# A transposed copy of x, norms applied behind the products, and the last recurrent layer's input added by VectorE

## The edit

The host hands over a transposed copy of x beside x; SyncE loads it into `xT`, and the q, k and v products read it directly. The mean's part is taken out of the weights once, at the start (their column means are subtracted), and the factor 1/sqrt(variance) is applied by those who read the products: ScalarE's relu and v copy, VectorE's elu. ScalarE has a new pass `em` (exp minus 1), so that the elu can take the factor in the same instruction. In the same way the second norm's factor goes behind the ffn product (`a_x3`), and `a_t3` transposes `x2` itself. For the last recurrent layer VectorE adds the layer's input to the scan's result in SBUF (`m_res`), and `m_turn` has one transpose there instead of two accumulating ones. The table of times is new for all pieces.

```diff
+APART_FROM = PER_SEQ - 1 * DIRS
...
+            def move_in_t(s, q):
+                sp.dma_start(xT[:, :, :], dram(xt_v, s, q)).then_inc(ld_t[q].sem, 16)
...
+            def load_t(s, q):
...
+                sp.wait_ge(A["pv"].sem, A["pv"].at(s, NT * q - 1))
+                sp.wait_ge(A["qk"].sem, A["qk"].at(s, NT * q - 1))
+                move_in_t(s, q)
...
-            def a_xn(s, j):
-                i = j % NT
-
-                act.wait_ge(A["rs1"].sem, A["rs1"].at(s, j // NT))
-                act.wait_ge(A["t1"].sem, A["t1"].at(s, j - 2))
-                nc.scalar.activation(xn[:, j % 2], xa[:, j], ACT.Identity, scale=a_rs[:, 0, i:i + 1],
-                                     bias=a_rs[:, 1, i:i + 1]).then_inc(A["xn"].sem, 1)
-
-            def a_t1(s, j):
-                act.wait_ge(A["t1"].sem, A["t1"].at(s, j))
-                act.wait_ge(A["pv"].sem, A["pv"].at(s, j - 1))
-                act.wait_ge(A["qk"].sem, A["qk"].at(s, j - 1))
-                nc.scalar.activation(xnT[:, :, :], product["t1"].rearrange("p (c t) -> p c t", c=C), ACT.Copy)\
-                    .then_inc(A["e1"].sem, 1)
...
-                nc.scalar.activation(em[:, :], a0[:, :], ACT.Relu, scale=-1.0).then_inc(A["relu"].sem, 1)
+                nc.scalar.activation(em[:, :], a0[:, :], ACT.Relu, scale=a_rs[:, q, 1, i:i + 1]).then_inc(A["relu"].sem, 1)
...
+            def a_em(s, j):
+                act.wait_ge(A["exp"].sem, A["exp"].at(s, j))
+                nc.scalar.activation(em[:, :], em[:, :], ACT.Copy, bias=-1.0).then_inc(A["em"].sem, 1)
...
-            def a_n2(s, j):
-                act.wait_ge(A["rs2"].sem, A["rs2"].at(s, j))
-                act.wait_ge(A["t3"].sem, A["t3"].at(s, j - 1))
-                nc.scalar.activation(n2[:, :], x2[:, j % 2], ACT.Identity, scale=b_rs[:, 0, 0:1],
-                                     bias=b_rs[:, 0, 1:2]).then_inc(A["n2"].sem, 1)
...
-                nc.vector.scalar_tensor_tensor(qk[:, :], em[:, :], 1.0, a0[:, :], ALU.subtract, ALU.max)\
+                nc.vector.scalar_tensor_tensor(qk[:, :], a0[:, :], a_rs[:, q, 0, i:i + 1], em[:, :], ALU.mult, ALU.max)\
                     .then_inc(A["elu"].sem, 1)
...
-                nc.vector.tensor_tensor(xm[:, j], x2[:, j % 2], product["ffn"], ALU.add).then_inc(A["x3"].sem, 1)
+                dve.wait_ge(A["rs2"].sem, A["rs2"].at(s, j))
+                nc.vector.scalar_tensor_tensor(xm[:, j], product["ffn"], b_rs[:, 0, 0:1], x2[:, j % 2], ALU.mult, ALU.add)\
+                    .then_inc(A["x3"].sem, 1)
...
+            def m_res(s, arg):
+                q, v = arg
+                if v < APART_FROM:
+                    return
+                dve.wait_ge(U[q]["scan"].sem, U[q]["scan"].at(s, C * v + C - 1))
+                nc.vector.tensor_tensor(gh[:, v % 2], gh[:, v % 2], hs[:, DIRS * q + v % DIRS], ALU.add)\
+                    .then_inc(U[q]["res"].sem, 1)
...
-            def a_t1(s, j):
-                pe.wait_ge(A["xn"].sem, A["xn"].at(s, j))
-                transpose_tile("t1", xn[:, j % 2], s, j, A["e1"])
-
             def a_qk(s, j):
-                pe.wait_ge(A["e1"].sem, A["e1"].at(s, j))
+                q, i = divmod(j, NT)
+                pe.wait_ge(ld_t[q].sem, ld_t[q].at(s, 0))
                 free_for("qk", s, j, A["elu"])
-                tile_product(a0[:, :], [xnT[:, c] for c in range(C)], [wqkv[:, c, 0:2 * D] for c in range(C)], A["qk"])
+                tile_product(a0[:, :], [xT[:, c, i * P:(i + 1) * P] for c in range(C)], [wqkv[:, c, 0:2 * D] for c in range(C)], A["qk"])
...
-                pe.wait_ge(A["n2"].sem, A["n2"].at(s, j))
-                transpose_tile("t3", n2, s, j, A["e3"])
+                pe.wait_ge(A["x2"].sem, A["x2"].at(s, j))
+                transpose_tile("t3", x2[:, j % 2], s, j, A["e3"])
...
-                pe.wait_ge(U[q]["scan"].sem, U[q]["scan"].at(s, C * v + C - 1))
-                terms = (gh[:, v % 2], hs[:, DIRS * q + v % DIRS])[:1 if v < DIRS else 2]
+                if v < APART_FROM:
+                    pe.wait_ge(U[q]["scan"].sem, U[q]["scan"].at(s, C * v + C - 1))
+                else:
+                    pe.wait_ge(U[q]["res"].sem, U[q]["res"].at(s, v - APART_FROM))
+                terms = (gh[:, v % 2], hs[:, DIRS * q + v % DIRS])[:2 if DIRS <= v < APART_FROM else 1]
```

More of the change, by code:

```diff
@@ L111 @@
     "pe": {
[L112 to L119, removed]
+        "A": {"qk": 3.0459, "v": 3.5298, "t2": 14.2182, "w1": 15.9601, "w2": 17.7028, "t3": 20.0404, "ffn": 21.2444,
+              "t4": 23.1664},
@@ new lines @@
+        "M": {"z": (0.0176, 1.5125), "h": (0.817, 1.5317), "turn": (3.4071, 3.4192), "back": (4.8316, 4.9132)},
+        "S": {"fuse": ((32.2126, 32.3714, 32.5271, 32.6228), (52.5624, 52.6044, 52.6679, 52.8076)),
+              "f_t": ((36.4282, 37.4042), (54.0826, 55.0433)),
+              "f_g": ((38.1597, 38.6961, 40.5124, 41.0607, 42.4636, 42.6186, 44.3349, 44.3616), (55.6025, 56.9676,
+             57.3468, 57.845, 59.1165, 59.8612, 60.9224, 62.4971)),
+              "f_o": ((45.9444, 46.1815, 47.6244, 48.3475), (64.0382, 64.2417, 66.3565, 67.6391))},
@@ L120 @@
     },
     "act": {
[3 rows of a table removed]
[L125 to L129, removed]
[3 rows of a table added]
+              "norm": (3.7094, 3.7196, 3.7328, 3.7721), "back": (4.4987, 4.5898)},
+        "S": {"f_n": ((32.8355, 32.8452, 33.0864, 34.4914), (53.0669, 53.1707, 53.2439, 53.608)),
+              "f_t": ((37.2544, 37.411), (54.6942, 55.3277)),
+              "f_g": ((37.5159, 38.017, 41.0337, 41.2567, 42.0619, 43.5979, 44.3456, 44.8923), (56.1939, 57.232,
+             58.434, 58.9661, 58.9697, 61.5396, 61.5501, 62.8822))},
@@ L130 @@
     },
     "dve": {
[3 rows of a table removed]
[L135 to L138, removed]
[3 rows of a table added]
+        "M": {"nb": 1.5821, "clip": 1.684, "scan": (1.7433, 1.8439), "stat": (2.7126, 2.7241, 2.8361, 2.9212),
+              "mean": 3.061, "res": 2.0009},
@@ L139 @@
+        "S": {"ln1": (-37.4117, -19.3592), "x4": ((32.0045, 32.4023), (52.1422, 52.1534)),
+              "f_ln": (32.4442, 52.6526),
+              "out": ((45.714, 47.4003, 48.0449, 48.2489), (63.4275, 64.0844, 65.971, 67.9086))},
     },
     "pool": {
[L141 to L145, removed]
+        "A": {"kvg": (4.3488, 4.6492, 5.0989, 5.3912), "rmsa": 10.0154, "rmsb": 12.405, "rmsc": 14.2826,
+              "mv2": 18.2242, "mv3": 21.4322},
@@ L146 @@
+        "M": {"mean": 3.4644},
+        "S": {"ln1": (-37.2231, -17.8124),
+              "keep": (2.4273, 4.0149, 7.0309, 9.659, 21.3678, 23.1811, 27.5241, 30.4953),
+              "f_ln": (32.7391, 53.2423), "xb": (34.2643, 58.5901)},
     },
@@ L149 @@
         "M": {},
-        "S": {"load": (-47.934, -31.777), "store": (41.702, 60.326)},
+        "S": {"load": (-44.367, -30.5104), "store": (48.3652, 69.5721), "load_t": (-43.9064, -27.7196)},
     },
@@ L199, in run_all, with build @@
         period(t)
-def build(nc, x, wqkv_d, w12f_d, wgru_d, wfuse_d, ff1_d, ff2_d, cols_d, rows_d, lam_d, eye_d, out):
+def build(nc, x, xt, wqkv_d, w12f_d, wgru_d, wfuse_d, ff1_d, ff2_d, cols_d, rows_d, lam_d, eye_d, out):
     ctx = ExitStack()
@@ L252, in build @@
         xa = sb("xa", NJ, D)
-        xn = sb("xn", 2, D)
+        xT = sb("xT", C, T)
         a_st = sb("a_st", NT, 6)
         a_mv = sb("a_mv", NT, 2)
-        a_rs = sb("a_rs", 2, NT)
-        xnT = sb("xnT", C, P)
+        a_rs = sb("a_rs", PAIR, 2, NT)
         em = sb("em", 2 * D)
@@ L277, in build @@
         b_rs = sb("b_rs", 2, 2)
-        n2 = sb("n2", D)
         n2T = sb("n2T", C, P)
@@ L305, in build @@
         a0, a1 = bank("a0"), bank("a1")
-        in_bank = {"t1": "a0", "qk": "a0", "v": "a1", "t2": "a1", "w1": "a1", "w2": "a0", "t3": "a0", "ffn": "a1", "t4": "a1"}
+        in_bank = {"qk": "a0", "v": "a1", "t2": "a1", "w1": "a1", "w2": "a0", "t3": "a0", "ffn": "a1", "t4": "a1"}
         product = {name: (a0 if b == "a0" else a1)[:, 0:D] for name, b in in_bank.items()}
@@ L312, in build @@
         ld_x = [Event(sem(f"ld_x{q}"), 1, 16) for q in range(PAIR)]
+        ld_t = [Event(sem(f"ld_t{q}"), 1, 16) for q in range(PAIR)]
         A = {n: event("a_" + n, k, e) for n, k, e in (
-            ("bn1", NJ, nc.vector), ("mv1", NJ, nc.vector), ("neg1", PAIR, nc.gpsimd),
-            ("rs1a", PAIR, nc.gpsimd), ("rs1b", PAIR, nc.gpsimd), ("rs1", PAIR, nc.gpsimd),
-            ("xn", NJ, nc.scalar), ("t1", NJ, nc.tensor), ("e1", NJ, nc.scalar), ("qk", NJ, nc.tensor), ("pv", NJ, nc.tensor),
+            ("bn1", NJ, nc.vector), ("mv1", NJ, nc.vector), ("rs1a", PAIR, nc.gpsimd), ("rs1b", PAIR, nc.gpsimd), ("rs1", PAIR, nc.gpsimd),
+            ("em", NJ, nc.scalar), ("qk", NJ, nc.tensor), ("pv", NJ, nc.tensor),
             ("relu", NJ, nc.scalar), ("v", NJ, nc.scalar), ("exp", NJ, nc.scalar), ("elu", NJ, nc.vector),
@@ L322, in build @@
             ("w1", NJ, nc.tensor), ("gelu", NJ, nc.scalar), ("w2", NJ, nc.tensor), ("x2", NJ, nc.vector),
```

(106 more changed lines are left out.)

## The computation

```python
x = x + attn(layernorm(x))      # per position: rms norm, q, k, v; elu; 16x16 products over heads; two rms norms; W1, gelu, W2
x = x + layernorm(x) @ ternary(weight).T
# recurrent stack, forwards and backwards over the 512 positions, 4 layers each:
#   z = sigmoid(Wz h + bz); t = tanh(Wh h + bh); a = clip(1 - z)
#   h_new[s] = a[s] * h_new[s-1] + z[s] * t[s];  if layer > 0: h_new = h_new + h
#   h = layernorm(h_new) * gamma + beta
x = x + concat(h_fwd, h_bwd) @ fusion_W + fusion_b
x = x + gelu(layernorm(x) @ w1 + b1) @ w2 + b2
```

## The kernel as it stood

| | |
|---|---|
| measured time, median of 3 | 4616.35 us (4614.01 to 4616.62) |
| profiled execution, its own time | 4615.0 us |
| its span in the trace | 4613.2 us |
| TensorE (PE) busy | 4392.0 us, 95% |
| VectorE (DVE) busy | 4182.9 us, 91% |
| ScalarE (ACT) busy | 3073.5 us, 67% |
| GpSimd (POOL) busy | 2903.4 us, 63% |
| chain that ended last, shares | PE 62%, DVE 24%, issue 11%, POOL 2%, ACT 1% |

### Profiler output for the unedited kernel

How to read it: one execution, slowest core, us unless ns; L and a number is a source line. 1 busy time by engine, 2 the same in 40 slices (tenths; PEclk the granted TensorE clock), 3 DMA queues, 4 the chain that set the end, 5 groups by cost and what they waited for, 6 DMA issues and landing times.

```text
span 4613.2 us, 67610 instructions
## 1 busy us (share of the span) xinstructions
PE 4392.0 (95%) x18178; PEld 2802.2 (61%) x18178; DVE 4182.9 (91%) x6809; ACT 3073.5 (67%) x5691; POOL 2903.4 (63%) x3620
## 2 busy tenths in 40 slices
PE   3678999999999999999999999999999999999998
PEld 1345656666666666666666666666666666666665
DVE  7999999999999999999999999999999999998442
ACT  2456777676777666767767676776767777766553
POOL 4666676676767667576765767766676766666110
PEclk7679999999999999999999999999999999999999
DMA  2000000000000000000000000000000000000000
GB/s 86 5 5 5 6 10 10 5 11 10 6 10 10 11 5 11 10 6 10 10 11 6 11 10 6 10 10 6 10 6 15 6 10 10 6 10 1 10 5 10
DMA packets 35685, 47.63 MB, mean 10 GB/s; under 512 B 1440, under 2 KB 34336, under 8 KB 34848
## 3 DMA queue, kind: packets, MB, share of 16 engines
q1 hardware_dynamic: 34368, 39.09, 2.6%
q10 hardware_dynamic: 864, 3.35, 0.2%
HBM read 25.66 MB, written 16.78 MB: 9 GB/s over the span
## 4 chain that ended last, share of the span: by engine, by line
PE 62%; DVE 24%; issue 11%; POOL 2%; ACT 1%; DVEq 0%; DMA 0%; ACTq 0%; POOLq 0%
PE pz L1036 12%; PE ph L1036 12%; PE pf L968 9%; PE a L968 7%; PE tu L1055 6%; PE pf L1092 6%; DVE prod L784 5%; DVE gh L877 3%; PE tu L1066 3%; PE tu L968 3%; DVE prod L756 3%; DVE wv L792 2%; DVE m_st L884 2%; DVE kv L768 2%; PE a L999 2%
## 5 line engine op out<-in xcount | busy, mean ns | idle before, releaser
L443 POOL TENSOR_TENSOR prod_g<-ve,qk 128x512 f32<-128x512 f32 x512 | 750.0, 1483 | 71.0 <-DVE qk L743 67.9
L1036 PE MATMUL pz<-hs,wgru 128*128 128x512 f32 x1536 | 728.5, 597 | 0.0
L1036 PE MATMUL ph<-hs,wgru 128*128 128x512 f32 x1536 | 723.0, 593 | 0.0
L877 DVE TENSOR_TENSOR_SCAN gh<-ga,gh 128x512 f32<-128x512 f32 x512 | 657.9, 1304 | 4.7
L612 ACT ACTIVATE ga<-pz,bz_half 128x512 f32<-128x512 f32 x512 | 353.1, 690 | 432.2 <-PE pz L1036 431.8
L634 ACT ACTIVATE mn<-tu,m_rs 128x256 f32<-128x256 f32 x1024 | 495.7, 563 | 209.7 <-POOL m_rs L416 207.9
L641 ACT ACTIVATE hs<-tu,cols 128x512 f32<-128x512 f32 x512 | 375.4, 784 | 348.2 <-PE tu L1066 347.8
L792 DVE TENSOR_REDUCE wv<-prod 128x128 f32<-128x2048 f32 x256 | 583.6, 2280 | 3.9
L784 DVE TENSOR_TENSOR prod<-qk,kv 128x2048 f32<-128x2048 f32 x256 | 583.6, 2280 | 0.4
L408 POOL TENSOR_TENSOR r<-r,neg_half 128x16 f32<-128x16 f32 (+1 forms) x256 | 542.3, 2118 | 20.0
L412 POOL TENSOR_TENSOR m_rs<-m_mv,consts 128x4 f32<-128x4 f32 x256 | 55.3, 216 | 756.0 <-DVE m_mv L892 750.4
(11 more groups left out here) (118 smaller groups left out, 9060.1 us busy)
## 6 DMA issues: line engine op xcount, KB each, us to landing
xa<-in_x SPq DMA_DIRECT2D x32, 512.0 KB, 3.9
out_x<-xf SPq DMA_DIRECT2D x32, 512.0 KB, 2.9
wgru<-in_wgru SPq DMA_DIRECT2D x1, 4096.0 KB, 23.9
ff<-in_ff ACTq DMA_DIRECT2D x2, 1024.0 KB, 11.8
wqkv<-in_wqkv SPq DMA_DIRECT2D x1, 768.0 KB, 7.8
w12f<-in_w12f ACTq DMA_DIRECT2D x1, 768.0 KB, 8.3
wfuse<-in_wfuse SPq DMA_DIRECT2D x1, 512.0 KB, 24.5
rows<-in_rows ACTq DMA_DIRECT2D x1, 392.0 KB, 3.3
```

The lines of the kernel that those rows point to most:

```text
L443: nc.gpsimd.tensor_tensor(first_d[:, d], v_dh[:, d].unsqueeze(2).broadcast_to([P, 2, HD, H]), k_eh.unsqueeze(1).broadcast_to([P, 2, HD, H] ...
L877: nc.vector.tensor_tensor_scan(h_t, a_t, h_t, 0.0, ALU.mult, ALU.subtract)\
L1036: last = nc.tensor.matmul(zh[z][:, :], wgru[:, v, z, i, c * P:(c + 1) * P], src[:, i], start=i == 0, stop=i == C - 1)
```

## On the chip

The kernel needs nearly the same time, 0.32% more.

The changed kernel takes 4630.76 us (median of 8 runs, 4626.72 to 4632.48), the kernel before 4615.14 us on the same chips (8 runs, 4612.19 to 4616.69). The ratio is 1.0032 with a 95% interval of 1.0021 to 1.0043: it is slower, by about 15 us, where 47 us less was forecast.

A forecast was written before the change was run, and what follows sets the result against it. TensorE was taken as the bound, about 271 us a pair; with both engines needing about 264 us plus 1.5% loss, 268.3 us a pair, some 45 to 50 us less over 16 pairs: 4568 us, range 4520 to 4615 us.

The forecast's parts named there:

- What bounds the kernel: Steady stretch, middle 262 us windows: TensorE bounds, busy 259.6 us at full granted clock; VectorE busy 250.8 to 251.0 us.
- The work moved: Per pair: TensorE loses 48 transposes, 5.2 us, falling to about 263.4 us; VectorE gains 4.8 us, rising to about 264.3 us.
- two even engines that feed each other in a fixed order I take to lose 1.5%: TensorE and VectorE, each needing about 264 us a pair, lose 1.5% to waiting, giving 268.3 us a pair.
- that 3.5 us of transposes for 4.8 us of VectorE time is worth having: Last recurrent layer, per pair: 32 transposes of 0.109 us leave TensorE; four additions of 1.2 us go to VectorE.
- The rival named in the prediction: Additions between scan and transposes make both engines wait in turn: 272.5 us a pair, 4637 us; slower by over 0.2%: 0.11.
- The chance of 0.11 for slower: Whole kernel: chance 0.11 of slower by over 0.2%, against 0.80 for faster by over 0.2% and 0.09 within.
- Scaling by 16 pairs: Whole kernel: about 3 us less a pair, over 16 pairs some 45 to 50 us, a few given back at the start.

## Review

### Why the prediction failed

The forecast was 4568 us, 47 us less than before; measured were 4630.76 us, 15 us more. The main cause is the exposed back edge of the loop over the pairs on TensorE, worth some 30 us; the addition on VectorE, put down as a gain, costs another 21 us once the edge is covered.

**What bounds the kernel: right. The work moved: right for TensorE, too much for VectorE.** TensorE was taken as the bound before, 259.6 of every 262 us busy; the change was to take 5.2 us a pair of transposes from it and add 4.8 us a pair of additions to VectorE. The transposes went as counted: in the loop TensorE is busy for 3.4 us less a period, and the lower clock behind the gap hides some 1.6 us more (1.8 us in ten of eleven periods). The addition took 1.22 us (1.2 assumed), but the scans became shorter (mean 1.30 to 1.20 us), and VectorE was busy for 262.0 us a period where 264.3 us was forecast. So the extra time did not come from more work.

**The step that failed: "two even engines that feed each other in a fixed order I take to lose 1.5%", hence 268.3 us a pair.** The mean of the loop's 11 periods was 272.4 us, and TensorE idled 6.6 us in each, where it had idled 2.3 us before. The sum put the new order of work at nothing. The largest part of the loss was not a general one between two full engines; it sat at one spot, the back edge of the loop over the pairs. A taken branch holds TensorE's sequencer for 3.3 to 3.9 us in both kernels; before the change, products queued ahead of it covered all but 0.4 us at most. The change's new order of work put a feed-forward product of 3.6 us from just ahead of the branch to behind it. So TensorE stood still for 2.67 us a period instead of 0.31, its clock fell to 1.2 GHz behind the gap in ten of eleven periods and made the next product up to 1.8 us longer, and VectorE waited 7.33 us for the displaced product.

**The main cause, shown both ways.** With that one product moved back ahead of the branch, and everything else of the change kept, the kernel took 4598.04 us: some 30 us faster than the changed kernel and 0.29% faster than the one before; the loop's 11 periods became 30.2 us shorter. That move also took the product past one recurrent product, which was not tested apart. With the opposite move made in the kernel before, where the product passes the branch alone, that kernel became 18.9 us slower.

**A second miss of the sum: that 3.5 us of transposes for 4.8 us of VectorE time is worth having.** It was put down as a gain in full on TensorE. With the branch covered, leaving the addition out (TensorE folds the last layer's input in again) gave 4576.75 us, 21.3 us faster than with it; with the branch exposed it was only some 6 us, which is not clear of noise, and why it is less there is not shown. The scan's consumer on TensorE stands in a chain (scan, addition, transposes, statistics, norm, transposes back). With the addition TensorE is busy for only 1.6 us less a period and idles 2.9 us more, because results reach it later (over four periods it waited 16.1 us for the addition and the norm, and 6.2 us without the addition): the loop is 14.5 us longer, and most of the rest lies before it. What is left of the change, the transposed x with the norms behind the products under the new order of work, pays 35.7 us, 0.77%, without the addition and with the branch covered; what the new order alone is worth in that was not separated.

**The rival named in the prediction was near in time but not in kind.** It gave 4637 us through VectorE and TensorE waiting for each other in turn around the additions. Such waits exist and cost 21 us once the branch is covered, but removing the additions alone left the kernel at 4621.96 us, still 0.22% slower than before; covering the branch made it faster. The chance of 0.11 for slower was too small: the diff replaced the whole table of orders, and the prediction looked only at the operations.

**Scaling by 16 pairs was too generous.** The gain a pair was multiplied by all 16 pairs. With the product moved back only the loop's 11 periods were shorter, 20.2 us in all against the kernel before, while the parts before and after it took 4.4 us more (2.4 us and 2.0 us).

### What to carry to other kernels

Where a loop on the engine that sets the time ends in a branch, look at what that engine has queued ahead of it: here 3.6 us of products covered a branch of 3.3 to 3.9 us and 1.2 us of them exposed it in every iteration, and a schedule that sorts work by time can move a product across that line unnoticed. When a change brings a new order for everything, read the order at the loop's edge as well as the operations that changed. And work moved off the bounding engine counts in full only if its result does not then arrive later in the chain that this same engine waits for.

### What the runs showed of the hardware

A compare-and-branch on TensorE took 3.3 to 4.2 us when taken and 0.08 us when not; on VectorE, ScalarE and GpSimd the same loop's branch never showed over 0.07 us, taken or not. Products queued before the branch go on meanwhile: with 3.62 us of them at most 0.4 us was exposed (0.78 us once, where the branch took 4.2 us), with 1.16 us of them 2.5 to 2.7 us.

Gaps of 2.5 to 2.7 us were followed by a lower granted clock in ten of the changed kernel's eleven periods. The length of the gap alone did not decide it: with the addition taken back to TensorE, gaps of 2.57 and 2.70 us were followed by full clock and others of 2.53 and 2.55 us were not. The gaps of 1.7 to 2.0 us in the kernel before with the product moved were all followed by full clock.

VectorE and GpSimd held each other up in the two pairs of operations below, all of them with two inputs in SBUF. GpSimd's small operation for the norm takes 0.20 us at the median, but up to 2.16 us in the changed kernel, and 1.08 us on the average, 275.5 us in all against 55.3 us before. What that costs the kernel was not tested. All of them, then one beside a product of VectorE:

```profile
L430 POOL TENSOR_TENSOR m_rs<-m_mv,consts x256: 200/204/2157, 228.9 to 4563.7; 128x4 f32<-128x4 f32 x128
```

```profile
2328.99 2.26 DVE L809 TENSOR_TENSOR prod<-qk,kv 128x2048 f32<-128x2048 f32 x1
```

```profile
2329.23 2.07 POOL L430 TENSOR_TENSOR m_rs<-m_mv,consts 128x4 f32<-128x4 f32 x1 [3.06 <-DVE m_mv L927]
```

It starts 0.24 us into VectorE's large product and ends with it, at 2331.3 us. Before the change it never took over 0.37 us. In the other direction, with the feed-forward product moved back ahead of the branch, the same kind of VectorE product took 4.45 us instead of 2.28 us when GpSimd's operation of 2.38 us had started 0.07 us ahead of it. The Trainium skill says in "Trainium Architecture — The Big Picture", section "What this means for kernel authors", that the port pair shared by VectorE and GpSimd is an exclusive lock and no split of bandwidth; both rows agree with it.
